# Variance of y from transposes, mean folded into the projection's weights, the stage unrolled, and expert blocks of 256 rows

## The edit

In the output stage the mean over channels is taken out of the weights once (each column of the scaled projection less its mean over the channels), so y is projected as it was loaded. The variance is taken from y transposed by TensorE into PSUM, with VectorE's `bn_stats` and `bn_aggr`; the pass that centred y, the squares on ScalarE, their sum on TensorE and the turning of the variance row are gone. All loops of the stage are unrolled, and the waits are written group by group; the gate's bias is added on VectorE. GpSimd keeps the low halves of the tokens and weights. In the expert stage a block has MG = 256 rows rather than G = 384, and there are 39 blocks rather than 27; the zeroing of `xs` goes in 75 transfers rather than 51.

```diff
+MT = 2
+MG = MT * P
+MNG = T // MG
+EG = 2 * MNG + EX - 1
+ROOM = EX * T + (EX - 1) * MG
 CHUNKS = 24
-THRESH, LOWER, BASE = EG, EG + NG, EG + NG + EX * EX
+THRESH, LOWER, BASE = EG, EG + MNG, EG + MNG + EX * EX
...
-        sq = s.sb("sq", [P, SLOTS, G])
...
+        ystats, ymv = s.sb("ystats", [P, GT, 2, 6]), s.sb("ymv", [P, GT, 2])
+        ystd, yrstd = [s.sb(f"ystd{u}", [P, 2, GT]) for u in range(2)], s.sb("yrstd", [P, GT])
+        po, pst = s.ps("po", [P, GT, BANK]), s.ps("pst", [P, 2, BANK])
+        pt, pg = [s.ps(f"pt{v}", [P, BANK]) for v in range(2)], s.ps("pg", [P, BANK])
...
+            dve.wait_ge(scaled, 1)
+            dve.wait_ge(col_sum, 1)
+            nc.vector.tensor_tensor(wo[:, :, :], wo[:, :, :], po[:, 1, 0:D].rearrange("p (a d) -> p a d", a=1).to_broadcast([P, SLOTS, D]),
+                                    ALU.subtract).then_inc(centred, 1)
+            dve.wait_ge(centred, 1)
...
-            def centre(g, v):
-                dve.wait_ge(mean_ready, g + 1)
-                nc.vector.tensor_tensor(yt[v][:, :, :], yt[v][:, :, :],
-                                        pm[:, 0:G].rearrange("p (a g) -> p a g", a=1).to_broadcast([P, SLOTS, G]),
-                                        ALU.subtract).then_inc(centred, 1)
...
+            def gather(g, t):
+                dve.wait_ge(y_turned, g * GT + t + 1)
+                for half in range(2):
+                    ins = nc.vector.bn_stats(ystats[:, t, half, :], pst[:, half, 0:D])
+                ins.then_inc(y_taken, 1)
+            def variance(g):
+                dve.wait_ge(y_taken, g * GT + GT)
+                for t in range(GT):
+                    chain.mark(nc.vector.bn_aggr(ymv[:, t, :], ystats[:, t, :, :]))
+                chain.wait()
+                nc.vector.tensor_copy(ystd[g % 2][:, 0, :], ymv[:, :, 1]).then_inc(yvar_ready, 1)
+                dve.wait_ge(yvar_ready, g + 1)
...
+            for t in range(GT):
+                gather(0, t)
+            variance(0)
+            residual(0)
+            for t in range(GT):
+                gather(1, t)
+            variance(1)
+            dve.wait_ge(loaded, 80)
+            chain(nc.vector.tensor_copy(carry[:, :], route[:, BASE:ROUTE]))
+            moments(0)
+            norm(0)
+            for g in range(NG):
+                if g + 1 < NG:
+                    residual(g + 1)
+                if g + 2 < NG:
+                    gather(g + 2, 0)
+                if g + 1 < NG:
+                    moments(g + 1)
+                if g + 2 < NG:
+                    gather(g + 2, 1)
+                if g + 1 < NG:
+                    norm(g + 1)
+                if g + 2 < NG:
+                    gather(g + 2, 2)
+                    variance(g + 2)
                 if g:
-                    place(0)
-                order(g)
-            with dve.Fori(1, NG // 2 - 1) as i:
-                for v in range(2):
-                    g = i * 2 + v
-                    residual(g + 1, i + v, 1 - v)
-                    centre(g + 2, v)
-                    norm(g + 1, 1 - v)
                     place(g - 1)
-                    order(g)
-            residual(NG - 1, NG // 2 - 1, 1)
-            norm(NG - 1, 1)
-            for g in range(NG - 2, NG):
-                place(g - 1)
                 order(g)
             place(NG - 1)
...
+            for j in range(SLOTS):
+                ins = nc.tensor.matmul(po[:, 1, 0:D], mean_w[:, :], wo[:, j, :], start=j == 0, stop=j == SLOTS - 1)
+            ins.then_inc(col_sum, 1)
...
-            def mean(g, i, v):
-                pe.wait_ge(y_in[v], i * 16 + 16)
-                pe.wait_ge(rooted, g + 1)
...
+            def turn_y(g, t):
+                pe.wait_ge(y_in[g % 2], g // 2 * 16 + 16)
+                if g or t:
+                    pe.wait_ge(y_taken, g * GT + t)
                 for j in range(SLOTS):
-                    ins = nc.tensor.matmul(pm[:, 0:G], mean_w[:, :], yt[v][:, j, :], start=j == 0, stop=j == SLOTS - 1)
-                ins.then_inc(mean_ready, 1)
-            def project(g, v):
-                pe.wait_ge(centred, g + 1)
-                pe.wait_ge(x1_ready, g + CREDIT)
-                for t in range(GT):
-                    for j in range(SLOTS):
-                        ins = nc.tensor.matmul(po[:, t, 0:D], yt[v][:, j, t * P:(t + 1) * P], wo[:, j, :],
-                                               start=j == 0, stop=j == SLOTS - 1)
-                ins.then_inc(projected, 1)
-                pe.wait_ge(squared, ready(g))
+                    ins = nc.tensor.transpose(pst[:, j // DC, j % DC * P:(j % DC + 1) * P], yt[g % 2][:, j, t * P:(t + 1) * P], ident[:, :])
+                ins.then_inc(y_turned, 1)
...
+            def project(g, t):
+                if t == 0:
+                    pe.wait_ge(centred, 1)
+                    if g:
+                        pe.wait_ge(po_free, g)
                 for j in range(SLOTS):
-                    ins = nc.tensor.matmul(pm[0:1, 0:G], mean_w[:, 0:1], sq[:, j, :], start=j == 0, stop=j == SLOTS - 1)
-                ins.then_inc(row_ready, 1)
-            def turn_variance(g):
-                pe.wait_ge(row_copied, g + 1)
-                settle(pe, pe_held)
-                for t in range(GT):
-                    ins = nc.tensor.matmul(pm[:, G + t:G + t + 1], var_row[:, t * P:(t + 1) * P], ones[0:1, 0:1], start=True, stop=True)
-                ins.then_inc(var_ready, 1)
-            def turn(g, v):
-                pe.wait_ge(normed, g + 1)
-                pe.wait_ge(copied, g + 1)
+                    ins = nc.tensor.matmul(po[:, t, 0:D], yt[g % 2][:, j, t * P:(t + 1) * P], wo[:, j, :],
+                                           start=j == 0, stop=j == SLOTS - 1)
+                if t == GT - 1:
+                    ins.then_inc(projected, 1)
...
             for g in range(2):
+                for t in range(GT):
+                    turn_y(g, t)
+                    project(g, t)
+            pe.wait_ge(loaded, 80)
+            for g in range(NG):
+                ahead = g + 2 < NG
+                if ahead:
+                    turn_y(g + 2, 0)
                 if g:
                     count(g - 1)
+                turn(g, 0)
+                turn(g, 1)
+                if ahead:
+                    project(g + 2, 0)
+                turn(g, 2)
+                if ahead:
+                    for t in range(1, GT):
+                        turn_y(g + 2, t)
+                        project(g + 2, t)
                 score(g)
             count(NG - 1)
...
-            def square(g, v):
-                act.wait_ge(centred, g + 1)
-                nc.scalar.activation(sq[:, :, :], yt[v][:, :, :], ACT.Square).then_inc(squared, 1)
...
+            root_y(0)
+            root_y(1)
+            root(0)
+            for g in range(NG):
+                copy(g)
+                if g + 1 < NG:
                     root(g + 1)
+                high(g)
                 weights(g)
+                if g + 2 < NG:
+                    root_y(g + 2)
...
+        xg = [s.sb(f"xg{u}", [P, MT, 2, D], F16) for u in range(2)]
+        xt = [s.sb(f"xt{u}", [P, 2, DC, MG], F16) for u in range(2)]
+        act_out = [s.sb(f"act_out{v}", [P, 2, MG]) for v in range(2)]
+        hh, hl = s.sb("hh", [P, HT, MG], F16), s.sb("hl", [P, HT, MG], F16)
+        yo = [s.sb(f"yo{u}", [P, MT, D]) for u in range(2)]
...
-                            ins = nc.tensor.matmul(ph[jj % 2][:, j % 2, 0:G], wt[u][:, d, a, j * P:(j + 1) * P], xt[u][:, b, d, :],
+                            ins = nc.tensor.matmul(ph[jj % 2][:, j % 2, 0:MG], wt[u][:, d, a, j * P:(j + 1) * P], xt[u][:, b, d, :],
                                                    start=n == 0, stop=n == len(terms) - 1)
                     ins.then_inc(h_ready, 1)
-                    if between and 1 <= jj <= GT:
+                    if between and 1 <= jj <= MT:
...
-                        for t in range(GT):
+                        for t in range(MT):
                             for n, (h, a) in enumerate(((hh, 0), (hl, 0), (hh, 1))):
```

More of the change, by code:

```diff
@@ L322, in _ @@
                 sp.wait_ge(zeroed, 9)
[L323 to L326, removed]
+                rows = zero[:, :].rearrange("p (a d) -> p a d", a=1).to_broadcast([P, MT, 2 * D])
+                for g in range(ROOM // MG // FILLS):
+                    sp.dma_start(tok_groups(empty, MT)[k * (ROOM // MG // FILLS) + g], rows).then_inc(emptied, 16)
+                sp.wait_ge(emptied, 16 * (ROOM // MG // FILLS))
         @block.gpsimd
@@ L894, in ss2d_out @@
+        ystd, yrstd = [s.sb(f"ystd{u}", [P, 2, GT]) for u in range(2)], s.sb("yrstd", [P, GT])
+        po, pst = s.ps("po", [P, GT, BANK]), s.ps("pst", [P, 2, BANK])
+        pt, pg = [s.ps(f"pt{v}", [P, BANK]) for v in range(2)], s.ps("pg", [P, BANK])
+        shaped, loaded = s.sem("shaped"), s.sem("loaded")
+        y_in, x_in = [s.sem(f"y_in{u}") for u in range(2)], [s.sem(f"x_in{u}") for u in range(2)]
```

(149 more changed lines are left out.)

205 lines of the change are left out of this document (55 added, 150 removed).

## The program it belongs to

```python
# end of the first mixer; y has C = 768 channels per token
mu = jnp.mean(y, -1, keepdims=True)
var = jnp.mean(jnp.square(y - mu), -1, keepdims=True)
y = (y - mu) * lax.rsqrt(var + 1e-05) * out_norm_w + out_norm_b
out = jnp.einsum('bhwc,oc->bhwo', y.astype(x.dtype), out_proj_w)
...
# first feed-forward, on _ln_t(x + out)
scores = jnp.einsum('bsd,de->bse', x, gate_w) + gate_b
probs = jax.nn.softmax(scores, axis=-1)
topk_vals, topk_idx = jax.lax.top_k(probs, TOP_K)      # TOP_K = 2 of 4
...
h = jax.nn.gelu(jnp.einsum('bsd,edh->ebsh', x, w1) + b1[:, None, None, :], approximate=False)
y = jnp.einsum('ebsh,ehd->ebsd', h, w2) + b2[:, None, None, :]
out = jnp.einsum('bse,ebsd->bsd', masked, y)
```

## The kernel as it stood

| | before |
|---|---|
| median of 3 runs | 4823.99 us (4820.28 to 4836.84) |
| profiled execution, its own time | 4823.72 us |
| its span | 4820.6 us |
| PE busy | 3931.7 us (82%) |
| DVE busy | 3245.3 us (67%) |
| POOL busy | 2139.0 us (44%) |
| ACT busy | 1869.5 us (39%) |
| HBM read, written | 556.97 MB, 154.76 MB |

### Its profile

One profiled execution on the slowest core, in us unless ns is written; L12 is line 12 of the kernel. 1 busy time (PEld: TensorE's weight loads), 2 busy tenths in 40 slices (PEclk: granted clock), 3 DMA queues, 4 the chain that ended last, 5 costly groups with the idle time before them and its releaser, 6 DMA issues. The chain is left out here.

```text
span 4820.6 us, 51103 instructions
## 1 busy us (share of the span) xinstructions
PE 3931.7 (82%) x17214; PEld 2176.8 (45%) x17214; DVE 3245.3 (67%) x3556; ACT 1869.5 (39%) x2665; POOL 2139.0 (44%) x1269
## 2 busy tenths in 40 slices
PE   4678867786778578699859999999688969888868
PEld 3333423343334233355536666666454535555522
DVE  6899879988998899635522332332457967777765
ACT  4544454445444544223322222222275622112235
POOL 4299729972997299535520000000265633333300
PEclk9899979997999799898879999999899968888989
DMA  4167716771675167646554444444371221221221
GB/s 155 52 215 222 224 57 213 223 221 60 214 226 134 59 208 224 187 148 219 187 218 171 172 165 170 173 165 168 120 267 66 80 83 60 64 65 60 64 72 69
DMA packets 305483, 713.42 MB, mean 148 GB/s; under 512 B 36180, under 2 KB 165384, under 8 KB 301640
## 3 DMA queue, kind: packets, MB, share of 16 engines
q1 hardware_dynamic: 284280, 631.55, 40.8%
q0 software_dynamic: 16128, 66.07, 3.9%
q10 hardware_dynamic: 4944, 14.22, 0.7%
HBM read 556.97 MB, written 154.76 MB: 148 GB/s over the span
## 5 line engine op out<-in xcount | busy, mean ns | idle before, releaser
L825 POOL TENSOR_TENSOR c_cb<-c_h,c_cb 128x768 f32<-128x768 f32 x576 | 1028.3, 1812 | 39.7 <-DVE c_h L798 30.7
L719 PE MATMUL c_py<-c_cb,ss2d_ident 128*128 128x512 f32 (+1 forms) x2304 | 874.2, 514 | 4.1 <-POOL c_cb L825 4.0
L719 PEld LDWEIGHTS c_py<-c_cb,ss2d_ident 128*128 128x128 f32 x2304 | 424.1, 198 | 391.4 <-issue 335.4
L1650 POOL DMA_INDIRECT g_ye<-yd,l_yat x72 | 77.1, 1070 | 1026.4 <-DVEq L1566 1006.2
L798 DVE TENSOR_TENSOR_SCAN c_h<-c_a,c_carry,c_pb 128x768 f32<-128x768 f32 x288 | 509.7, 1797 | 0.0
L1364 PE MATMUL m_ph<-m_xt,m_wt 128*128 128x384 f16 x2916 | 494.0, 328 | 2.0 <-DMA m_wt<-wsp 1.7
L1378 PE MATMUL m_py<-m_wt,m_hh 128*128 128x384 f16 x1944 | 478.3, 326 | 0.0
L740 ACT ACTIVATE c_a<-ss2d_dt,ss2d_aneg 128x768 f32<-128x768 f32 x432 | 402.6, 933 | 192.8 <-DVE c_h L798 170.3
L705 PE MATMUL c_pb<-ss2d_bc,ss2d_sel 96*64 96x512 bf16 (+3 forms) x1152 | 234.1, 354 | 288.7 <-DVE c_h L798 241.4
L1412 ACT ACTIVATE m_act_out<-m_ph,m_b 128x384 f32<-128x384 f32 x324 | 170.2, 577 | 714.4 <-PE m_ph L1364 714.4
L785 DVE TENSOR_TENSOR c_pb<-c_pb,ss2d_du 128x768 f32<-128x768 f32 x432 | 406.2, 941 | 8.7 <-PE c_pb L705 8.1
(11 more groups left out here) (326 smaller groups left out, 7408.4 us busy)
## 6 DMA issues: line engine op xcount, KB each, us to landing
c_cb<-cd SPq DMA_DIRECT2D x384, 384.0 KB, 4.2
m_wt<-wsp SPq DMA_DIRECT2D x54, 2304.0 KB, 8.6
c_cb<-cd SPq DMA_DIRECT2D x384, 192.0 KB, 4.1
c_bb<-cd SPq DMA_DIRECT2D x96, 384.0 KB, 4.9
xs<-a_zero SPq DMA_DIRECT2D x51, 576.0 KB, 7.7
c_bb<-cd SPq DMA_DIRECT2D x96, 192.0 KB, 4.4
o_wc<-in_wm POOLq DMA_DIRECT2D x24, 768.0 KB, 8.6
wsp<-o_ws POOLq DMA_DIRECT2D x24, 768.0 KB, 5.8
```

The source lines that it names most:

```text
L719: ins = nc.tensor.matmul(py[:, top:end], ident[:, :], cb[m % CBUFS][:, top:end], start=False, stop=n == NS - 1)
L825: nc.gpsimd.tensor_tensor(cb[m % CBUFS][:, :], h[m % HBUFS][:, :], cb[m % CBUFS][:, :], ALU.mult).then_inc(weighed, 1)
```

## Expected

The prediction took TensorE to bound both changed stages. From 4824 us it took 75 us for the output stage and 25 us for the expert stage, giving about 4722 us, 8 in 10 between 4675 and 4770 us.

## Timing with the edit

The kernel now needs 2.6% less time.

The changed kernel takes 4693.03 us (median of 4 runs, 4687.74 to 4707.11) against 4822.14 us for the kernel before in the same series: a ratio of 0.9737, 95% interval 0.9699 to 0.9774. The profiled execution of the changed kernel took 4687.74 us, its span is 4686.0 us.

The account below looks back on a forecast made before the run.

Parts of the forecast that it names:

- TensorE as the bound of both stages before the change: Output and expert stages: TensorE busy 322 of 355 us in the steady output stage, 938 of 939 us over 26 expert blocks.
- The products of the mean and the squares go, 10.2 us per group.: Output stage: mean matmuls and sums of squares go, 68.4 and 44.3 us over eleven groups, with the waits around centring.
- The new period, 23 us per group.: Output stage: a group takes 23 us after the change, 6.5 us less than about 29.6 us.
- GpSimd's weight loop then binds beside TensorE, because the next load starts only after the split.: Output stage: where TensorE no longer holds the weight loop up, one split follows the last by 20.5 us.
- the 21 us that the forecast gave TensorE alone: Output stage: TensorE alone would need some 21 us per group, with about 2.5 us of added transposes of y.
- VectorE would meet a busier GpSimd: Output stage: VectorE's short operations meet a busier GpSimd; no separate size given, the group taken as 23 us.
- The output stage gains about 80 us, less 5 us for centring the weights during set-up.: Output stage: 6.5 us less for 12 groups, about 80 us, less 5 us of set-up; 75 us in the sum.
- A 256-column product costs about 110 ns, a block of 256 rows 24.3 us.: Expert stage: weight load stays hidden; 39 blocks take 948 us against 975 us for 27, 27 us less.
- The way to the other side: Expert stage: 256-column matmuls held at 162 ns add some 220 us, ending near 4940 us; slower by over 0.3%: 0.04.

## Review

### Why the prediction was right

The forecast was 4722 us with a range of 4675 to 4770; measured were 4693.03 us. The direction and TensorE as the bound of both stages before the change held, and so, nearly, did the new period of the output stage. The gain was 129 us, 27 us more than the 102 us forecast; most of the difference, 18 us by the runs of the parts, comes from one mis-sized term.

The main cause of the measured outcome is that TensorE, which bounded both stages, has less to do and fewer trips to wait for. The new output stage alone took 4725.65 us, 92.8 us less than the kernel before (ratio 0.9812), and the 256-row blocks alone 4786.07 us, 32.4 us less (0.9939). Within the output stage, from its first load of y to the expert stage's first fetch, the traces give this ladder:

| program | stage, us | step, us |
|---|---|---|
| before | 441.5 | |
| loops unrolled | 427.6 | 13.9 |
| and y not centred by VectorE | 405.7 | 21.9 |
| the changed stage, with as many matmuls as mean and squares had | 385.1 | 20.6 |
| the changed stage | 354.1 | 31.0 |

The steps hold in this order only. Without the centring, TensorE's waits for VectorE's centred y are gone (19.6 us over the twelve groups), which is most of the second step. The third replaces several things: the variance row's products (10.6 us in eleven groups), the gate bias's, and a mean at 0.483 us per record (the projection's took 0.325 at a granted clock of 1.00) go, and 2.5 us of transposes a group come. It was not taken apart further.

**The products of the mean and the squares go, 10.2 us per group.** They go, but their own removal is worth only 31.0 us of stage, 2.6 us per group: with twelve such products put back into each group the kernel took 4723.13 us. Of the 31.0 us, 16.7 us fall ahead of the first gate scores (the products of four columns near the end of a group's work on TensorE); a steady group grows by only 1.6 us, from 23.6 to 25.2 us. With them TensorE works 98% of the time at a granted clock of 0.99, and without them 82% at 0.85. The forecast survived because it didn't book the whole 10.2 us; it set a period by what would bind next.

**The new period, 23 us per group.** Measured: 23.6 us, over nine periods.

**GpSimd's weight loop then binds beside TensorE, because the next load starts only after the split.** The size was right and the mechanism half right. With the weight splitting moved behind the stage a group took 20.5 us, close to the 21 us that the forecast gave TensorE alone, so the weight work adds 3.0 us. But GpSimd is not at its own limit: in 186 us of the steady stage it is busy 133.8 us and itself waits 30.0 us for VectorE. The load behind the split acts through ScalarE, which stands 42.0 us of the 186 for it and has the root of the variance of y behind its weight passes; VectorE waits 16.8 us for that root and TensorE 21.8 us for VectorE. The forecast's remark that VectorE would meet a busier GpSimd held too: its 1.36 us addition took 3.8 us in the mean.

**The output stage gains about 80 us, less 5 us for centring the weights during set-up.** This is the mis-sized term: 75 us were forecast for the output stage, and it gained 92.8 us when run alone (83 to 99 us by its interval of 0.9795 to 0.9828). In the traces the stage itself is 87.4 us shorter in the changed kernel and 83.7 us with the new output stage alone. Two sizes were off. The steady period of the kernel before is 30.6 us by its gate scores, not the 29.6 us that came from dividing 355 us by twelve, so nine steady periods gained 63.8 us and not 58.5. And the saving per group was taken as if all twelve groups ran in the steady state. The stretch from the first load of y to the first gate scores, in which the first three groups are projected, gained 23.5 us, with the centring of the weights in it, where three times 6.5 us less the 5 us of set-up make 14.5. The first two groups run before the pipeline fills, with no weight work beside them. In the timeline after, the transposes that open group 0, group 1 and the group after them stand at

```profile
2034.69 0.82 PE L1158 MATMUL o_pst<-o_ident,o_yt 128*128 128x128 f32 x6
...
2050.60 0.82 PE L1158 MATMUL o_pst<-o_ident,o_yt 128*128 128x128 f32 x6
...
2065.68 0.82 PE L1158 MATMUL o_pst<-o_ident,o_yt 128*128 128x128 f32 x6
```

so they took 15.9 and 15.1 us, 8 us less each than the 23 us forecast. Before the change these two groups, from the start of one mean's products to the next (2034.78, 2061.19 and 2087.37 us), took 26.4 and 26.2 us, so they gained 10.5 and 11.1 us rather than 6.5.

**A 256-column product costs about 110 ns, a block of 256 rows 24.3 us.** Measured 109.3 ns and 24.15 us; 27 us less were forecast, of which the sum used 25, and the blocks alone gave 32.4 us (21 to 37 us by their interval). The gain is padding: 39 blocks of 256 are 9,984 rows and 27 of 384 are 10,368, at 94.3 and 94.0 ns a row. The weights loaded rose, HBM reads from 556.97 to 615.45 MB, and TensorE did not wait for them: it is busy 914.93 of 916 us.

**The way to the other side**, a 256-column product held at 162 ns by its weight load, did not happen: it took 109.3 ns.

### What to carry to other kernels

Removing work from the engine that binds is worth what the next bound leaves of it (here 1.6 us of a steady period for 7.7 us of products): look for that bound in the profile of before, and count the first groups of a pipeline apart from the steady ones, since they run without the work of later steps beside them (here 15.9 and 15.1 us, against 23.6 us for a steady one). Read a period from the same event in successive groups, over as many as there are, and not from the number of groups in a window. A pass between two engines inside a group (mean, subtract, project) can cost nearly as much as the arithmetic that goes with it (here 21.9 us of stage against 31.0), and linear steps of that kind can often be moved into weights once. Where blocks are padded to a fixed count, compare the cost per row at both sizes; when it is equal, the smaller block gains about the padding it saves (here 94.3 and 94.0 ns a row, 36 us of padding, 32.4 us measured).

### What the runs showed of the hardware

With more work on TensorE its granted clock was higher. With twelve unneeded products of 384 columns put into each group of the changed output stage (24 records, in twelve groups 93 us at the 3.87 us in which twelve of them pass at a granted clock of 1.00), the granted clock over a steady stretch was 0.99 (2125.90 to 2310.00 us) rather than the changed kernel's 0.85 (2104.00 to 2290.00 us), and the stage grew by 31 us.

In the changed kernel the first projection of a group waits for VectorE, but it isn't the length of that wait that goes with a lowered clock:

```profile
2052.68 4.11 PE L1168 MATMUL o_po<-o_wo,o_yt 128*128 128x384 f32 x12 [1.26 <-DVE o_xo L995]
...
2110.47 6.29 PE L1168 MATMUL o_po<-o_wo,o_yt 128*128 128x384 f32 x12 [0.22 <-DVE o_xo L995]
...
2230.25 6.13 PE L1168 MATMUL o_po<-o_wo,o_yt 128*128 128x384 f32 x12 [4.27 <-DVE o_xo L995]
```

The same twelve records take 6.29 us after 0.22 us of waiting and 6.13 us after 4.27 us, at granted clocks of 0.65 and 0.67. Ahead of both stand the 18 records of the gate scores (2.07 us), and then transposes and the products that count the ranks, with waits between them. The first row stands in the opening, before any gate scores: 4.11 us after 1.26 us of waiting, at a granted clock of 1.00. No run took the gate scores away alone, so what lowered the clock is not shown beyond that.

VectorE's bias addition took longer when it started inside GpSimd's weight split. In the timeline of the changed kernel the addition starts inside the split, here two subtractions in a row, and ends 1.2 us after it, about the 1.36 us that it takes elsewhere:

```profile
2229.49 6.15 POOL L1127 TENSOR_TENSOR o_ws<-o_wc,o_ws 128x1536 f16<-128x1536 f32 x2
2230.14 6.73 DVE L999 TENSOR_TENSOR o_xo<-o_xo,o_bias 128x1152 f32<-128x1152 f32 x1
```

Of the stage's twelve bias additions four start inside a split; they take 5.55 to 6.73 us, and each ends 1.2 us after the split. The other eight take 1.36 us each, as in the run with the splits moved behind the stage. What makes the addition take longer there is not shown.
